# A single pass of the last layers for all eight tiles, and four ranges in place of five in the last unit

### What is the reference?

```python
w = jnp.einsum('bf,of->bo', wfts, ft_w) + ft_b
b = jnp.einsum('bf,of->bo', bfts, ft_w) + ft_b
acc = stm * jnp.concatenate([w, b], axis=1) + (1.0 - stm) * jnp.concatenate([b, w], axis=1)
l1_x = jnp.clip(acc, 0.0, 1.0)
l2_x = jnp.clip(jnp.einsum('bi,oi->bo', l1_x, l1_w) + l1_b, 0.0, 1.0)
return jnp.einsum('bi,oi->bo', l2_x, l2_w) + l2_b
```

### What was edited?

The last unit's ranges for tiles 4 to 7 are four, of 38, 24, 13 and 5 blocks. The first 38 blocks are multiplied for all eight tiles at once (256 columns), after the first range has been transposed; blocks 38 to 79 of tiles 0 to 3 are multiplied before that, in four parts released by single pieces. The last layers run once, for all eight tiles, behind all products, with operands twice as wide, and one store. ScalarE's and GpSimd's steps for the first half are gone. Of the unit before (first half of `bfts`) the early product of six tiles is gone; all 80 blocks are multiplied for eight tiles, and the last 32 of them are kept back, eight at a time, until pieces 1, 3, 4 and 5 of the last unit have been transposed. Ahead of that unit TensorE runs 48 products of five tiles into `p_y`, whose result is not used (a loop of 24 turns).

```diff
--- before.py
+++ after.py
@@ -28,29 +28,29 @@
 
 HALF_T = TILES // 2
 HALVES = ((0, 40), (40, 40))
-RANGES = ((0, 30), (30, 20), (50, 15), (65, 10), (75, 5))
+RANGES = ((0, 38), (38, 24), (62, 13), (75, 5))
 PIECES = ([(0, 80, 0)] + [(first, blocks, t) for t in range(1, HALF_T) for first, blocks in HALVES]
           + [(first, blocks, t) for first, blocks in RANGES for t in range(HALF_T, TILES)])
 FIRST_PIECES = 2 * HALF_T - 1
 
 
-SPREAD = ((0, 20), (20, 20), (40, 20), (60, 10), (70, 10))
-STEPS = (*((FIRST_PIECES - 1 + i, first, blocks, 0, HALF_T) for i, (first, blocks) in enumerate(SPREAD)),
+
+KEPT = ((1, 48, 8), (3, 56, 8), (4, 64, 8), (5, 72, 8))
+SPREAD = ((38, 14), (52, 14), (66, 7), (73, 7))
+STEPS = (*((FIRST_PIECES + i, first, blocks, 0, HALF_T) for i, (first, blocks) in enumerate(SPREAD)),
+         (FIRST_PIECES + HALF_T, *RANGES[0], 0, TILES),
          *((FIRST_PIECES + (i + 1) * HALF_T, first, blocks, HALF_T, HALF_T)
-           for i, (first, blocks) in enumerate(RANGES)))
-
-FIRST_DONE = len(SPREAD) - 1
-X1_FIRST, X2_FIRST, Y_FIRST = range(FIRST_DONE + 2, FIRST_DONE + 5)
-
-
-AHEAD_B, AHEAD_T = 24, 6
+           for i, (first, blocks) in enumerate(RANGES) if i > 0))
+
+
+WARM, WARM_T = 24, 5
 
 W_SPLIT = 8
 W_BLOCKS = BLOCKS // W_SPLIT
 
 
 GROUPS = HALF_T
-GN = Q
+GN = 2 * Q
 PAIRS = GROUPS * NQ
 
 
@@ -117,22 +117,17 @@
         l2_diag = sb("l2_diag", [P, PAIRS])
         mixed = [sb(f"mixed{s}", [P, N]) for s in range(SIDES)]
         w_sums = sb("w_sums", [P, N])
-        b_sums = sb("b_sums", [P, N // 2])
-        x1_raw = sb("x1_raw", [P, GN])
-        x2_raw = sb("x2_raw", [P, GN])
-        y_raw = sb("y_raw", [PAIRS, GN])
-        x1 = [sb(f"x1_{h}", [P, GN]) for h in range(2)]
-        x2 = [sb(f"x2_{h}", [P, GN]) for h in range(2)]
-        y_out = [sb(f"y_out{h}", [PAIRS, GN]) for h in range(2)]
+        x1 = sb("x1", [P, GN])
+        x2 = sb("x2", [P, GN])
+        y_out = sb("y_out", [PAIRS, GN])
 
         acc = [ps(f"acc{s}", [P, 512]) for s in range(SIDES)]
         p_cols = ps("p_cols", [P, 512])
         p_stm = ps("p_stm", [P, 512])
         p_l1w = ps("p_l1w", [P, 512])
-
-        p_x1 = [p_stm, ps("p_x1", [P, 512])]
-        p_x2 = [p_l1w, ps("p_x2", [P, 512])]
-        p_y = [p_cols, ps("p_y", [P, 512])]
+        p_x1 = ps("p_x1", [P, 512])
+        p_x2 = ps("p_x2", [P, 512])
+        p_y = ps("p_y", [P, 512])
 
         first_loaded = [sem(f"first_loaded{half}") for half in range(2)]
         row_loaded = [sem(f"row_loaded{t}") for t in range(1, TILES)]
@@ -160,21 +155,8 @@
         l2_ready = sem("l2_ready")
         w_copied = sem("w_copied")
         w_mixed = sem("w_mixed")
-        first_summed = sem("first_summed")
-        first_copied = sem("first_copied")
-        first_mixed = sem("first_mixed")
         b_summed = sem("b_summed")
         b_mixed = sem("b_mixed")
-        x1_first_sum = sem("x1_first_sum")
-        x1_first_copied = sem("x1_first_copied")
-        x1_first_ready = sem("x1_first_ready")
-        x2_first_sum = sem("x2_first_sum")
-        x2_first_copied = sem("x2_first_copied")
-        x2_first_ready = sem("x2_first_ready")
-        y_first_sum = sem("y_first_sum")
-        y_first_copied = sem("y_first_copied")
-        y_first_ready = sem("y_first_ready")
-        first_stored = sem("first_stored")
         x1_sum = sem("x1_sum")
         x1_ready = sem("x1_ready")
         x2_sum = sem("x2_sum")
@@ -183,7 +165,7 @@
         y_ready = sem("y_ready")
         stored = sem("stored")
 
-        halves = out.rearrange("(h b r) o -> h b (r o)", h=2, r=Q)
+        by_pair = out.rearrange("(h b r) o -> b h (r o)", h=2, r=Q)
 
         rows = [x[:].rearrange("p (t h) f -> p t (h f)", h=2) for x in raw]
         eye = small[:, S_EYE:S_EYE + Q]
@@ -214,8 +196,7 @@
                              feats[1][:, tile, HALF_F + first * Q:HALF_F + (first + blocks) * Q]
                              ).then_inc(tail_loaded[i], 16)
             sp.wait_ge(y_ready, 1)
-            sp.dma_start(halves[1], y_out[1][:]).then_inc(stored, 16)
-            sp.wait_ge(first_stored, 16)
+            sp.dma_start(by_pair, y_out[:].rearrange("b (h r) -> b h r", h=2)).then_inc(stored, 16)
             sp.wait_ge(stored, 16)
 
         @block.gpsimd
@@ -234,17 +215,6 @@
             pool.wait_ge(mix_ready, 2)
             pool.wait_ge(w_copied, 1)
             nc.gpsimd.tensor_tensor(mixed[0][:], w_sums[:], mix[0][:], ALU.mult).then_inc(w_mixed, 1)
-            pool.wait_ge(first_copied, 1)
-            nc.gpsimd.tensor_tensor(mixed[1][:, 0:N // 2], b_sums[:], mix[1][:, 0:N // 2],
-                                    ALU.mult).then_inc(first_mixed, 1)
-            pool.wait_ge(x1_first_copied, 1)
-            nc.gpsimd.tensor_scalar(x1[0][:], x1_raw[:], 0.0, 1.0, ALU.max, ALU.min).then_inc(x1_first_ready, 1)
-            pool.wait_ge(x2_first_copied, 1)
-            nc.gpsimd.tensor_scalar(x2[0][:], x2_raw[:], 0.0, 1.0, ALU.max, ALU.min).then_inc(x2_first_ready, 1)
-            pool.wait_ge(cols_ready, 1)
-            pool.wait_ge(y_first_copied, 1)
-            nc.gpsimd.tensor_scalar(y_out[0][:], y_raw[:], cols[0:PAIRS, C_L2B:C_L2B + 1], None,
-                                    ALU.add).then_inc(y_first_ready, 1)
 
         @block.scalar
         def _(act):
@@ -270,16 +240,6 @@
 
             act.wait_ge(unit_done, 2)
             nc.scalar.copy(w_sums[:], acc[0][:, 0:N]).then_inc(w_copied, 1)
-            act.wait_ge(first_summed, 1)
-            nc.scalar.copy(b_sums[:], acc[1][:, 0:N // 2]).then_inc(first_copied, 1)
-            act.wait_ge(x1_first_sum, 1)
-            nc.scalar.copy(x1_raw[:], p_x1[0][:, 0:GN]).then_inc(x1_first_copied, 1)
-            act.wait_ge(x2_first_sum, 1)
-            nc.scalar.copy(x2_raw[:], p_x2[0][:, 0:GN]).then_inc(x2_first_copied, 1)
-            act.wait_ge(y_first_sum, 1)
-            nc.scalar.copy(y_raw[:], p_y[0][0:PAIRS, 0:GN]).then_inc(y_first_copied, 1)
-            act.wait_ge(y_first_ready, 1)
-            act.dma_start(halves[0], y_out[0][:]).then_inc(first_stored, 16)
 
         @block.vector
         def _(dve):
@@ -324,15 +284,15 @@
 
             dve.wait_ge(b_summed, 1)
             dve.wait_ge(mix_ready, 2)
-            nc.vector.tensor_tensor(mixed[1][:, N // 2:N], acc[1][:, N // 2:N], mix[1][:, N // 2:N],
+            nc.vector.tensor_tensor(mixed[1][:], acc[1][:, 0:N], mix[1][:],
                                     ALU.mult).then_inc(b_mixed, 1)
 
             dve.wait_ge(x1_sum, 1)
-            nc.vector.tensor_scalar(x1[1][:], p_x1[1][:, 0:GN], 0.0, 1.0, ALU.max, ALU.min).then_inc(x1_ready, 1)
+            nc.vector.tensor_scalar(x1[:], p_x1[:, 0:GN], 0.0, 1.0, ALU.max, ALU.min).then_inc(x1_ready, 1)
             dve.wait_ge(x2_sum, 1)
-            nc.vector.tensor_scalar(x2[1][:], p_x2[1][:, 0:GN], 0.0, 1.0, ALU.max, ALU.min).then_inc(x2_ready, 1)
+            nc.vector.tensor_scalar(x2[:], p_x2[:, 0:GN], 0.0, 1.0, ALU.max, ALU.min).then_inc(x2_ready, 1)
             dve.wait_ge(y_sum, 1)
-            nc.vector.tensor_scalar(y_out[1][:], p_y[1][0:PAIRS, 0:GN], cols[0:PAIRS, C_L2B:C_L2B + 1], None,
+            nc.vector.tensor_scalar(y_out[:], p_y[0:PAIRS, 0:GN], cols[0:PAIRS, C_L2B:C_L2B + 1], None,
                                     ALU.add).then_inc(y_ready, 1)
 
         @block.tensor
@@ -355,11 +315,8 @@
                 nc.tensor.matmul(acc[side][:, 0:N], ftb_all[:].rearrange("k a m -> k (a m)"), part_row[:],
                                  start=True, stop=False)
 
-            def add_l1_bias(h):
-                nc.tensor.matmul(p_x2[h][:, 0:GN], l1b_all[:].rearrange("k a m -> k (a m)"), one_row[:, 0:GN],
-                                 start=True, stop=False)
-
-            add_l1_bias(1)
+            nc.tensor.matmul(p_x2[:, 0:GN], l1b_all[:].rearrange("k a m -> k (a m)"), one_row[:, 0:GN],
+                             start=True, stop=False)
 
             def multiply_rows(group, half):
                 for b in range(half * HALF_B, (half + 1) * HALF_B):
@@ -381,6 +338,23 @@
                         start=False, stop=last and b >= first + blocks - NQ, skip_group_check=after)
                 return done
 
+
+            def add_groups(side):
+                by_group = mixed[side][:].rearrange("p (a g r) -> p g a r", g=GROUPS, r=Q)
+                for g in range(GROUPS):
+                    last = nc.tensor.matmul(p_x1[g * Q:(g + 1) * Q, 0:GN], cols[:, C_SEL:C_SEL + Q], by_group[:, g],
+                                            start=side == 0, stop=side == 1)
+                return last
+
+            def layer1():
+                for g in range(GROUPS):
+                    part = slice(g * Q, (g + 1) * Q)
+                    last = nc.tensor.matmul(
+                        p_x2[part, 0:GN],
+                        l1_diag[part, g * NQ:(g + 1) * NQ].rearrange("p q h -> p (q h)"), x1[part, :],
+                        start=False, stop=True)
+                return last
+
```

(74 more changed lines are left out.)

### Where does the old version spend its time?

One profiled execution on the slowest core, in us unless ns is written; L12 is line 12 of the kernel. 1 busy time (PEld: TensorE's weight loads), 2 busy tenths in 40 slices (PEclk: granted clock), 3 DMA queues, 4 the chain that ended last, 5 costly groups with the idle time before them and its releaser, 6 DMA issues.

```text
span 109.7 us, 2657 instructions
## 1 busy us (share of the span) xinstructions
PE 52.9 (48%) x1236; PEld 44.6 (41%) x1236; DVE 91.7 (84%) x61; ACT 14.8 (13%) x20; POOL 8.1 (7%) x14
## 2 busy tenths in 40 slices
PE   0003920000039959000029995723989706998771
PEld 0004810000039958000029994702556305988550
DVE  0003599999999957989899999999999999999941
ACT  0404999900000000000000000010000000001000
POOL 8903000000000000000000000020000000001120
PEclk9999999999999999995555599679599985589999
DMA  3999999999999999999999999999999999999500
GB/s 71 388 432 466 418 426 455 418 440 448 388 455 426 431 440 396 446 418 411 422 422 418 417 429 420 426 417 429 412 412 411 412 406 405 397 396 387 166 4 1
DMA packets 6474, 42.20 MB, mean 385 GB/s; under 512 B 800, under 2 KB 2336, under 8 KB 4160
## 3 DMA queue, kind: packets, MB, share of 16 engines
q1 hardware_dynamic: 6368, 41.95, 92.4%
q10 hardware_dynamic: 96, 0.10, 0.3%
HBM read 42.04 MB, written 0.00 MB: 383 GB/s over the span
## 4 chain that ended last, share of the span: by engine, by line
DMA 53%; PE 25%; DVE 12%; SPq 4%; issue 3%; ACT 0%
DMA raw<-wfts 44%; PE acc L367 12%; PE acc L377 11%; DVE raw L304 9%; DMA raw<-bfts 9%; SPq L207 3%; DVE raw L313 3%; SPq L205 1%; PE p_x L403 0%; PE p_l1w L359 0%; PE p_x L410 0%; DVE mixed L327 0%; ACT b_sums L274 0%; PE p_y L417 0%; DVE y_out L335 0%
## 5 line engine op out<-in xcount | busy, mean ns | idle before, releaser
L313 DVE STREAM_TRANSPOSE raw<-raw 128x2560 f32<-128x2560 f32 x16 | 44.1, 2812 | 2.9 <-DMA raw<-wfts 2.9
L304 DVE STREAM_TRANSPOSE raw<-raw 128x2560 f32<-128x2560 f32 (+6 forms) x36 | 45.2, 1326 | 0.2 <-DMA raw<-bfts 0.2
L367 PE MATMUL acc<-raw,w_diag 128*32 128x128 f32 x640 | 23.9, 322 | 33.8 <-DVE raw L313 30.7
L367 PEld LDWEIGHTS acc<-raw,w_diag 128*32 128x32 f32 x640 | 22.4, 132 | 35.0 <-issue 21.2
L377 PE MATMUL acc<-raw,w_diag 128*32 128x128 f32 (+3 forms) x528 | 23.3, 339 | 10.0 <-DVE raw L304 8.9
L377 PEld LDWEIGHTS acc<-raw,w_diag 128*32 128x32 f32 x528 | 17.2, 127 | 15.8 <-DVE raw L304 10.5
L263 ACT COPY w_diag<-w_cols 32x640 f32<-32x640 f32 x8 | 10.4, 1349 | 0.2 <-DVE w_cols L288 0.2
L287 DVE COPY to_all<-small 32x128 f32<-32x128 f32 x1 | 0.2, 215 | 9.5 <-DMA small<-params 9.5
L272 ACT COPY w_sums<-acc 128x256 f32<-128x256 f32 x1 | 0.4, 372 | 49.9 <-PE acc L367 49.9
L342 PE MATMUL p_cols<-small,to_all 32*128 32x38 f32 x2 | 0.6, 402 | 9.9 <-DVE to_all L287 9.9
L236 POOL TENSOR_TENSOR mixed<-w_sums,mix 128x256 f32<-128x256 f32 x1 | 0.7, 724 | 62.0 <-ACT w_sums L272 62.0
(11 more groups left out here) (45 smaller groups left out, 14.4 us busy)
## 6 DMA issues: line engine op xcount, KB each, us to landing
raw<-wfts SPq DMA_DIRECT2D x7, 2560.0 KB, 30.7
raw<-bfts SPq DMA_DIRECT2D x9, 1280.0 KB, 21.1
raw<-bfts SPq DMA_DIRECT2D x6, 640.0 KB, 13.2
raw<-wfts SPq DMA_DIRECT2D x2, 1280.0 KB, 7.3
raw<-bfts SPq DMA_DIRECT2D x4, 480.0 KB, 16.7
raw<-bfts SPq DMA_DIRECT2D x4, 320.0 KB, 15.0
raw<-bfts SPq DMA_DIRECT2D x4, 240.0 KB, 12.2
raw<-bfts SPq DMA_DIRECT2D x4, 160.0 KB, 9.2
```

The source lines that it names most:

```text
L304: return nc.vector.transpose(part, part)
L313: nc.vector.transpose(part, part).then_inc(rows_turned, 1)
L367: done = nc.tensor.matmul(acc[0][j * Q:(j + 1) * Q, group * HALF_T * Q:(group + 1) * HALF_T * Q], w_diag[:, b].rearrange("p q s o -> p (q ...
```

### What were the times without the change?

| | us |
|---|---|
| median of 3 runs | 111.14 (111.09 to 111.26) |
| profiled execution, own time | 111.53 |
| its span | 109.7 |
| VectorE busy | 91.7 (84%) |
| TensorE products busy | 52.9 (48%) |
| TensorE weight loads busy | 44.6 (41%) |
| mean DMA rate over the span | 385 GB/s |

### Did it help?

Run time went up by 0.74%.

The kernel after takes 111.97 us (median of 10 runs, 111.58 to 113.5); before took 111.15 us in as many. The ratio is 1.0074, 95% interval 1.0050 to 1.0097: slower by three quarters of a per cent. Its executions form two groups: of 16 (10 here, 6 in the first experiment) ten took 111.6 to 112.0 us and six 113.0 to 113.5. The profiled one is of the longer group: 113.09 us, span 111.1.

What follows compares the result with a forecast made beforehand. VectorE's transposes were taken to set the pace near the end, followed by TensorE's last products and a serial tail. Sums 0.3 us earlier against a tail 0.3 us dearer gave no change: 111.1 us, range 110.6 to 112.8.

Steps and rivals of the forecast that it cites:

- an earlier end of the sums: TensorE's last products near the end of the span: they end near 105.6 us, 0.3 us earlier than before.
- a wider serial tail: Mixing and six further steps behind the last products handle twice the width: together +0.3 us.
- a clock at half speed as the rival way: Eight-tile product at half clock for 3.4 us pushes 1.7 us of work behind it: 112.7 us; no separate chance given.
- The mixing: In the tail, 256 columns where it handled 128 in 0.30 us: some 0.1 us more.
- the six further steps: In the tail, six steps besides the mixing become twice as wide: some 0.03 us more each.
- the products behind the first range: Last unit on TensorE: 38 eight-tile blocks take 4.2 us from near 98.6, then 42 four-tile blocks take 2.8 us.
- the layer work of the first half leaves the stretch: First half's layer work no longer stands in the closing stretch: most of the 0.3 us gain.
- Fewer transposes save 0.1 us: VectorE, last unit: 23 pieces instead of 27 save some 0.1 us, so the last transpose ends near 104.8 us.

Runs made afterwards that it cites:

- the first experiment: The kernel after, run once more with no edit; 111.88 us (median of 6), ratio 1.0083 (1.0039 to 1.0128).

### Why was the prediction wrong?

The prediction was no change, 111.1 us, from an earlier end of the sums (-0.3 us) against a wider serial tail (+0.3 us), with a clock at half speed as the rival way. The measured time is 111.97 us, 0.82 more than before: a small loss where none was forecast.

**The main cause** is a serial tail of doubled width together with a last unit cut into four ranges instead of five, about 0.33 us each. With 44 unused products added in TensorE's waits, and so at full clock until the sums ended, the new kernel took 111.72 us, 0.50% above the kernel before. From there, a tail of half the width (with the first half of the output left out) took it to 111.38 us, 0.20% above, and five ranges in place of four (with 28 unused products) to 111.40, 0.18% above. Each is measured beside its own runs of the kernel before. The two savings are 0.30 and 0.32% of the time, together a little more than the whole 0.50%; the kernel with both was not run. In the schedule of the kernel before, four ranges alone cost even 0.9 us (112.09): 0.2 of it outside the span and the rest because TensorE came late to the end.

On top of this comes the clock: six of sixteen executions took about 1.4 us more, and in the one of them that has a trace it was the clock. The ten shorter ones, 111.58 to 112.02 us, have a median of 111.88; the 0.15 us between that and the 111.72 of the kernel with filled waits stay open.

Point by point:

- *The wider tail costs 0.3 us.* The mechanism was right, the size a little small. The mixing went from 0.29 to 0.42 us, each clip from 0.19 to 0.23, each product step from 0.31 to 0.36, and the tail from 3.82 to 4.22 us: +0.40. The mixing was put at 0.1 us more and measured 0.13; the six further steps were put at 0.18 together and measured 0.26. The Trainium skill, "VectorE: DVE Perf Modes", section on the TRN2 errata, has an operation that reads PSUM take 120 cycles plus one for each element at 0.96 GHz; 128 more columns are an estimate of 133 ns by it, and the trace agrees (425 against 292 ns). The fixed part does not fit: the same row gives an estimate of 258 ns for 128 columns, and 292 were measured.
- *The sums end 0.3 us earlier than before.* This step failed, and not by the new end, which was worked out as 105.6 us and measured 105.68 at full clock: the products behind the first range were put at 7.0 us and took 6.96. What failed was the end that it was compared with, 105.9 in the profiled execution of before. That execution was itself 0.4 us slower than the median (111.53 against 111.14, and a span of 109.7 where others are mostly 109.1 to 109.5). Its TensorE had stopped for 0.73 us with nothing to wait for, and its sums ended 0.97 us behind the last transpose, where it was 0.72 in six traces of the new schedule:

```profile
102.70 1.08 PE L377 MATMUL acc<-raw,w_diag 128*32 128x128 f32 x31 [0.73 <-issue]
```

  A kernel whose tail of 3.8 us ends at 109.3 has its sums at about 105.5, which is an estimate. So the new sums ended 0.1 to 0.2 us later than usual. The gain was counted from an execution that wasn't typical, and added to a median that was. That the layer work of the first half leaves the stretch was to give most of the gain; this is not shown, since the one kernel that had only the single pass stopped for 2.22 us on TensorE.
- *Fewer transposes save 0.1 us.* This failed too. Where VectorE had no wait between them, they took 23.25 to 23.27 us in 23 pieces, and 23.12 to 23.19 in 27. And the sums ended 0.72 us behind the last transpose both with the eight-tile product and with its work for the first four tiles done earlier, when TensorE waited for transposes between the ranges. The prediction's 105.6 us stood on the lengths of the products alone; a second limit, the last transpose and the five blocks behind it, lay at the same time, so nothing could be won by shorter work ahead of it.
- *Nothing changes outside the span.* This was not said but assumed, by carrying a difference of spans over to the time. Time less span was 1.75 to 1.89 us in every kernel with five ranges, old or new, and 1.93 to 2.12 in every kernel with four, old or new, with the loop or without it, with a narrow or a wide tail. That is 0.2 us, a quarter of the loss, and part of what the four ranges cost. Why four transfers fewer should cost this is open; in the profiled executions the kernels with five ranges, and only they, have a packet of the kind instruction on queue 14 inside the span, and a cause of that kind was not tested.
- *The clock as the strongest way to the other side.* It was named and is real. In one execution TensorE was busy for 2.39 of 4.30 us before the eight-tile product, the clock fell to half at 98.3 us, came back at 101.7, and the sums ended at 106.88; in another of the same program it was busy for 2.49 of 4.30, the clock stayed at 1.00, and they ended at 105.68. With the waits filled (3.77 of 4.30) none of five executions took longer than 111.81 us, nor did any of 21 more with a narrow tail or five ranges. The price was forecast as 1.6 us and was 1.2 to 1.5. It is not what made the typical execution slower.

The 38-block product for eight tiles, which looks like the risky part, costs nothing at full clock: with it taken apart, and half of its work done earlier, the kernel took 111.81 us, where the shorter executions with it took 111.69 to 111.88 beside it.

### What carries over to other kernels?

Doubling the columns of the serial tail made every one of its steps longer, 0.40 us in all, so work taken out of it and done between earlier products is worth keeping if that stretch has room; and where the end is bound by the last transpose, rearranging TensorE's work ahead of it gains nothing. Compare the profiled execution's own time with the median before adding anything to either, and look at time less span as well as at the span. TensorE with waits in front of a long product (busy for 2.39 and 2.49 of 4.30 us here) kept its clock in one execution and lost it in another; with unused products in the waits no execution of 26 was a long one.

### What did the runs show of the hardware?

- With the same program and nearly the same pattern of work the granted clock was 1.00 from 82 us to the end in one execution and 0.50 from 98.3 to 101.7 us in another. In the 5 us before the fall TensorE had waits of 0.2 to 0.9 us and none longer.
- TensorE can stop with nothing to wait for: 0.73 us in the kernel before, 1.07 us with four ranges in it, 2.22 us with the single pass in it, each near 101 to 103 us, and 1.8 to 2.5 us between the parts of the first matrix in all of them. Writing a short loop out as 48 products added 0.9 us to the span, where the last transfers came 0.86 us late for VectorE.
- With the ranges of the kernel before changed from five to four, and nothing else, so four transfers fewer, time less span went from 1.75 to 1.83 us to 1.93 to 2.00.
